# K and q stored twice, row by row in the order of the scores, and loaded with one transfer of 128 partitions per sequence

## The chip, the cores and the metric

The kernel runs on one core of one Trainium2 chip. Its time is the device time of one execution in microseconds (us), and the median of several runs is compared. Every profile is of one execution, with a time of its own.

## What is computed

One decoder layer on x (16 sequences of 100 steps, width 256), with 361 context rows per sequence. Cut to what matters here:

```
x = layernorm(x + mamba(x))                       # stage A: selective scan, width 512, 16 states
q = x @ wq + bq;  k = ctx @ wk + bk;  v = ctx @ wv + bv      # stage B
logits = einsum('bhqd,bhkd->bhqk', heads(q), heads(k)) / 4   # 16 heads of 16 values
attn = softmax(logits + mask * -1e9)
x = layernorm(x + einsum('bhqk,bhkd->bhqd', attn, heads(v)) @ wo + bo)
x = layernorm(x + moe(x))                         # stage C: 8 experts, 2 per row
```

The scores are asked for in more precision than one matmul of the fast number format (float32r) gives. So q and K are each split in a high part and a rest ("low"), and one matmul with 64 contracted rows (16 values of a head, four times: high and low of q against high and low of K) makes the scores of one head.

## The kernel before, in words

`program` runs three stages one after the other, each a block in which every engine has its own list of instructions and waits on semaphores. Stage A works on four quads of four sequences (400 columns), stage B on one sequence at a time, stage C on tiles of 128 rows.

**The way of K.** For each sequence TensorE makes K transposed in two halves of 128 rows (`keys`, line 1670; o is 0 or 1) from the context `ctxT`. ScalarE copies the high part to `k_sb` (`copy_k`, line 1440), VectorE writes the low part (`low_k`, line 1587). SyncE stores both parts of a half as 128 rows of 361 values into the DRAM tensor `k_parts` (`store_k`, line 1350: four transfers of 180.5 KB per sequence). `load_k` (line 1358) waits until all four have landed (`k_stored`) and loads them into `k4`, whose 128 partitions are two heads (u) times four slots (m: which part) times 16 values, with 8 head pairs side by side on each. It takes eight transfers, each into 16 partitions, 128 rows of 361 values apiece, so that each part is loaded twice.

**The way of q.** At a quad's end `store_q` (line 270) stores the two parts of q to `q_parts` with two transfers of 400 KB. `load_q` (line 1340) loads one sequence's 100 columns into `q4`, with eight transfers of 50 KB into 16 partitions each.

**Order on SyncE's queue.** Instructions stand in program order, and a wait holds what is behind it. In stage B's `lead`: load q of sequence 0; store K of sequence 0, load it; store K of sequence 1; store q of the last quad, which is made inside stage B; wait until all of q has landed (line 1375, `q_stored`). Then `body` for each sequence b: load the context of sequence b + 2 (`load_contexts`, line 1154), q and K of sequence b + 1, one slice of the experts' W1 (512 KB), and store K of sequence b + 2 when its halves are there.

**Order on TensorE in `lead`** (line 1763): keys of sequence 0, projections of the last quad, values of sequence 0, keys of sequence 1, transposes, `first_scores` of sequence 0 (line 1756: waits for its K and q), and only then the last quad's queries. In `body` (line 1784) each of four steps has four heads' scores (line 1692), transposes of the probabilities (line 1705) and the product with V (line 1719). In steps 1 and 2 stand the keys of sequence b + 2 (they wait for its context, `ctx_loaded`), at the end of step 3 the first scores of sequence b + 1.

The constants: DC = 2 halves, PARTS = 4 slots, HD = 16 values per head, PAIRS = 8 head pairs, KEYS = 361, KEYS_EVEN = 362.

Of the kernel before, what the change touches and what calls it, by code (L numbers as in the profile page):

```python
# [19 lines left out]
F32 = mybir.dt.float32  # L20
# [145 lines left out]

class QuadEnd:
# [4 lines left out]
    def __init__(self, pr, ctx, tag, first, shared, x1, x1T, q_sb, q_parts, q_stored, ident, eps, uses):  # L172
# [3 lines left out]
        self.q_parts, self.q_stored = q_parts, q_stored  # L176
# [83 lines left out]
    def copy_q(self, act, q, o):  # L260
        k = q - self.first
        if k >= 1 and o == 0:
            act.wait_ge(self.q_stored, 32 * k)
# [215 lines left out]
def stage_a(pr, x1, shared, q_parts, q_stored, bc_rows, ident, xe, y_rows, cleared, wb_loaded, ctx_loaded):  # L479
# [7 lines left out]
    with ExitStack() as ctx:  # L487
# [123 lines left out]
        end = QuadEnd(pr, ctx, "quad", 0, shared, x1, x1T, q_sb, q_parts, q_stored, ident, eps, uses)  # L611
# [4 lines left out]
        def _(sp):  # L616
# [66 lines left out]
            sp.wait_ge(q_stored, 32 * (QUADS - 1))  # L683
# [493 lines left out]
def stage_b(pr, x1, shared, q_parts, q_stored, k_parts, ident, lg, w1, w1_loaded, w_loaded, ctx_loaded, route, cleared,  # L1177
# [8 lines left out]
    with ExitStack() as ctx:  # L1186
# [9 lines left out]
        k_sb = sb("k_sb", [P, 2, DC, KEYS], F32R)  # L1196
# [101 lines left out]
        end = QuadEnd(pr, ctx, "last", QUADS - 1, shared, x1, shared.last_x1T, shared.last_q_sb, q_parts, q_stored,  # L1298
# [28 lines left out]
        STORES = DC * 2 * 16  # L1327
        SPREADS = 2 * PARTS * 16
        Q_LOADS = 2 * PARTS * 16
# [9 lines left out]
        def _(sp):  # L1339
            def load_q(seq, s, b):  # L1340
                wait(sp, s_full, seq.count(HEADS))
                alone(sp)
                for u in range(2):
                    for m, part in enumerate((0, 0, 1, 1)):
                        at = u * PARTS * HD + m * HD
                        sp.dma_start(q4[at:at + HD, s].bitcast(F32),
                                     q_parts[part, u * P:(u + 1) * P, bass.ds(b * STEPS, STEPS)]
                                     .rearrange("(t r) n -> r t n", r=HD)).then_inc(q_loaded[s], 16)

            def store_k(seq, s, name, o, before):  # L1350
# [16 lines left out]
            def lead(seq):  # L1367
# [7 lines left out]
                sp.wait_ge(q_stored, 32 * QUADS)  # L1375
# [28 lines left out]
        def _(pool):  # L1404
            pool.memset(v[:, :, :, :, 1].rearrange("p s n m r -> p (s n m) r"), 0.0).then_inc(consts, 1)
            pool.memset(eps[:], EPS).then_inc(consts, 1)
            pool.memset(k4[:, :, :, KEYS:].bitcast(F32), 0.0).then_inc(consts, 1)
# [27 lines left out]
        def _(act):  # L1435
# [4 lines left out]
            def copy_k(seq, name, o, stored):  # L1440
# [3 lines left out]
                act.activation(k_sb[:, 0, o], seq.bank(f"{name}K{o}")[:, 0:KEYS], ACT.Identity, bias=bk[:, o:o + 1]  # L1444
# [70 lines left out]
        def _(dve):  # L1515
# [71 lines left out]
            def low_k(seq, name, o, before):  # L1587
                dve.wait_ge(k_high, seq.count(DC, before + o + 1))
                ins = dve.scalar_tensor_tensor(out=k_sb[:, 1, o], in0=seq.bank(f"{name}K{o}")[:, 0:KEYS],
                                               scalar=bk[:, o:o + 1], in1=k_sb[:, 0, o].bitcast(F32),  # L1590
# [616 lines left out]
def program(nc, dram, out):  # L2207
    pr = Program(nc, dram)
    with ExitStack() as ctx:
# [8 lines left out]
        q_parts = nc.dram_tensor("q_parts", (2, D, TOKENS), F32, kind="Internal").ap()  # L2218
        k_parts = nc.dram_tensor("k_parts", (2, 2, D, KEYS), F32, kind="Internal").ap()
# [4 lines left out]
        stage_a(pr, x1, shared, q_parts, q_stored, bc_rows, ident, xe, y_rows, cleared, wb_loaded, ctx_loaded)  # L2224
# [3 lines left out]
        stage_b(pr, x1, shared, q_parts, q_stored, k_parts, ident, lg, w1, w1_loaded, wb_loaded, ctx_loaded,  # L2228
# [47 lines left out]
```

## Time and profile before

| | us |
|---|---|
| median of 3 runs | 1184.64 |
| lowest and highest run | 1184.38 and 1197.42 |
| the profiled execution | 1192.02 |
| its span, first to last instruction | 1190.0 |
| stage A (rough, from the span's start) | 0 to 481 |
| stage B | 481 to 894 |
| stage C | 894 to 1190 |

In the profile, PE is TensorE's matmuls, PEld its weight loads, DVE VectorE, ACT ScalarE, POOL GpSimd, SP SyncE; a q behind an engine's name is its sequencer, which issues transfers. Times in a window or a timeline count from the span's start. "DMA share" is the mean busy share of the core's 16 DMA engines, and it can pass 1 since the packets of one engine overlap. [...] "[2.18 <-DMA k<-k_parts]" at a row's end says that the engine stood idle for 2.18 us until the transfer from k_parts to k had landed.

### The profile page before, as it was taken

To read this page: it belongs to the slowest core of one execution; us is meant where nothing else is said; L and a number is where in the kernel's file an instruction comes from. 1 tells how busy PE (TensorE), PEld (TensorE's weight loads), DVE (VectorE), ACT (ScalarE), POOL (GpSimd) and SP (SyncE) were. 2 spreads that over 40 slices of the span, in tenths; PEclk is the share of its full clock that TensorE was granted. 3 is DMA by queue.
4 is the path that set the end of the run, shared out by engine and by line. 5 is a ranking of instruction groups with operands and counts; after the bars stand their busy time and mean duration, and the time that the engine had idled before them with its cause. 6 is when DMAs were issued, how large, how long until landed. Compare 5 with 4: busy or idle time off the path is not lost. (4 is left out here: it accounts for less than half of the span.)

```text
span 1190.0 us, 19339 instructions
## 1 busy us (share of the span) xinstructions
PE 981.0 (82%) x5792; PEld 673.6 (57%) x5793; DVE 771.4 (65%) x1632; ACT 542.6 (46%) x1402; POOL 524.3 (44%) x337
## 2 busy tenths in 40 slices
PE   6677668787887877789998999899772999999987
PEld 2333334343433433446666666666552999999975
DVE  4487989897999788357777788687754222222215
ACT  3447534853675354246555566455530332222222
POOL 0568886899789998000000000045044333333420
PEclk9599898988988988978888899799765999999997
DMA  3800353234204400679878989969916111111114
GB/s 100 283 5 14 111 194 108 68 138 142 83 16 193 121 0 28 112 146 180 141 160 153 156 165 170 161 124 215 230 28 212 32 35 35 35 35 35 35 37 161
DMA packets 103957, 130.99 MB, mean 110 GB/s; under 512 B 32408, under 2 KB 95276, under 8 KB 103772
## 3 DMA queue, kind: packets, MB, share of 16 engines
q1 hardware_dynamic: 94828, 118.22, 42.3%
q0 software_dynamic: 3584, 7.51, 2.0%
q10 hardware_dynamic: 5488, 4.57, 1.2%
q8 instruction: 27, 0.44, 0.2%
q14 instruction: 30, 0.25, 0.1%
HBM read 94.74 MB, written 35.52 MB: 109 GB/s over the span
## 5 line engine op out<-in xcount | busy, mean ns | idle before, releaser
L1099 PE MATMUL y_ps<-hb,ident 128*128 128x400 f32 x512 | 223.8, 574 | 109.4 <-POOL hb L723 99.2
L715 POOL TENSOR_TENSOR hb<-w,Bs 128x1600 f32<-128x1600 f32 x64 | 230.0, 3595 | 45.6 <-DVE w L995 41.5
L1099 PEld LDWEIGHTS y_ps<-hb,ident 128*128 128x128 f32 x512 | 102.3, 213 | 219.7 <-POOL hb L723 135.9
L841 ACT ACTIVATE dA<-w,decay 128x400 f32<-128x400 f32 x256 | 141.9, 587 | 156.8 <-DVE hb L971 107.7
L1461 ACT ACTIVATE w<-w,nmx 100x361 f32<-100x361 f32 x256 | 150.7, 590 | 118.3 <-DVE nmx L1550 118.3
L1537 DVE CUSTOM_DVE_ANT_0 w<-s_ps,early 100x361 f32<-100x361 f32 x256 | 126.3, 530 | 46.1 <-PE s_ps L1692 42.5
L723 POOL TENSOR_TENSOR hb<-hb,Cs 128x800 f32<-128x800 f32 x64 | 127.1, 1986 | 62.2 <-DVE hb L963 62.0
L2025 ACT ACTIVATE hT<-hT_ps,b1c 128x128 f32<-128x128 f32 x256 | 69.5, 382 | 174.5 <-PE hT_ps L2168 174.5
L1416 POOL COPY early<-inv 100x256 f32<-100x256 f32 x16 | 6.4, 400 | 296.1 <-DVE inv L1558 296.1
L2168 PEld LDWEIGHTS hT_ps<-xTt,early 128*128 128x128 f32 x1024 | 120.6, 194 | 3.5 <-issue 1.9
L2168 PE MATMUL hT_ps<-xTt,early 128*128 128x128 f32 x1024 | 121.1, 277 | 1.3 <-DVE xTt L2091 1.3
L963 DVE TENSOR_TENSOR_SCAN dA<-dA,hb 128x800 f32<-128x800 f32 x64 | 116.1, 1814 | 8.5 <-ACT dA L841 8.5
L963 DVE TENSOR_TENSOR_SCAN hb<-dA,hb 128x800 f32<-128x800 f32 x64 | 115.9, 1811 | 5.1 <-POOL hb L715 3.8
L2179 PE MATMUL y_ps_c<-w,hT 128*128 x512 | 115.9, 379 | 0.8 <-DVE y_sb L2111 0.8
L2179 PEld LDWEIGHTS y_ps_c<-w,hT 128*128 128x128 f32 x512 | 94.8, 190 | 12.8 <-issue 1.2
L1705 PE MATMUL t_ps<-ident,w 100*128 100x100 f32 (+1 forms) x768 | 95.0, 281 | 1.7 <-ACT w L1461 1.1
L1996 POOL DMA_INDIRECT y_rows<-y_sb,y_slot x32 | 31.4, 980 | 144.4 <-DVE y_sb L2116 144.4
L1705 PEld LDWEIGHTS t_ps<-ident,w 100*128 100x128 f32 (+1 forms) x768 | 83.2, 171 | 15.5 <-issue 10.7
L1692 PE MATMUL s_ps<-k,q 64*100 64x362 f32 x256 | 68.0, 445 | 21.1 <-DVE mx L1537 13.3
L2111 DVE TENSOR_TENSOR y_sb<-y_ps_c,b 128x256 f32<-128x256 f32 x32 | 13.6, 425 | 102.3 <-PE y_ps_c L2179 102.3
L1545 DVE COPY w<-t_ps 128x400 f32<-128x400 f32 x128 | 67.8, 569 | 4.1 <-PE t_ps L1705 2.9
L971 DVE TENSOR_TENSOR hb<-dA,Cs 128x800 f32<-128x800 f32 x64 | 63.5, 992 | 4.4
(282 smaller groups left out, 1400.4 us busy)
## 6 DMA issues: line engine op xcount, KB each, us to landing
k<-k_parts SPq DMA_DIRECT2D x128, 180.5 KB, 7.4
Bs<-bc_rows SPq DMA_DIRECT2D x16, 800.0 KB, 4.7
Cs<-bc_rows SPq DMA_DIRECT2D x16, 800.0 KB, 6.5
k_parts<-k_sb SPq DMA_DIRECT2D x64, 180.5 KB, 5.9
w<-in_L_ffn_W SPq DMA_DIRECT2D x16, 512.0 KB, 11.8
xe<-zeros SPq DMA_DIRECT2D x8, 935.2 KB
q<-q_parts SPq DMA_DIRECT2D x128, 50.0 KB, 2.6
early<-in_ctxT SPq DMA_DIRECT2D x16, 361.0 KB, 3.9
```

The costliest lines, as they stand in the source:

```text
L715: pool.tensor_tensor(hb[:, V % HB_RING:V % HB_RING + 2], du[:, q % 2, half(gp)].unsqueeze(1).to_broadcast(shape), Bs[:, n:n + 2].unsqueeze ...
L723: pool.tensor_tensor(hb[:, V % HB_RING], hb[:, V % HB_RING], Cs[:, n].unsqueeze(1).to_broadcast([P, HALF, QT]), ALU.mult).then_inc(hc_pool, 1)
L841: ins = act.activation(dA[V % 2][:, i * QT:(i + 1) * QT], delta[:, q % 2, g], ACT.Exp, scale=decay[:, g, n:n + 1])
L963: dve.tensor_tensor_scan(h if by_pool(V) else decays, decays, h, 0.0, ALU.mult, ALU.add).then_inc(scan_done, 1)
L1099: ins = pe.matmul(y_ps[i][:, 0:QT], ident[:], hb[:, V % HB_RING, i], start=False, stop=(n == STATES - 1))
L1461: ins = act.activation(prob[:, j % 2, h], prob[:, j % 2, h], ACT.Exp, bias=nmx[:, j % 2, h:h + 1], accum_out=rsum[:, s, head_of(j, h):head ...
L1537: dve.tensor_tensor_reduce(prob[:, j % 2, h], s_ps[h % 2][0:STEPS, 0:KEYS], mask[:], 1.0, -3.0e38, ALU.add, ALU.max, mx[:, j % 2, h:h + 1] ...
L1692: pe.matmul(s_ps[u][0:STEPS, 0:KEYS_EVEN], q4[rows, s, at], k4[rows, s, at], start=True, stop=True).then_inc(s_full, 1)
L1705: ins = pe.transpose(t_ps[n][0:rows, h * STEPS:(h + 1) * STEPS], prob[:, (j + 1) % 2, h, at:at + rows], ident[0:STEPS, 0:STEPS])
L2025: ins = act.activation(hT[:, s, f], hT_ps[s][f // 4][:, (f % 4) * P:(f % 4 + 1) * P], ACT.Gelu, bias=b1c[:, s, f:f + 1])
L2168: ins = pe.matmul(hT_ps[s][f // 4][:, (f % 4) * P:(f % 4 + 1) * P], w1_tile[:, s, c, f * P:(f + 1) * P], xTt[:, s, c], start=(c == 0), sto ...
L2179: ins = pe.matmul(y_ps[:, 0:D], hT[:, 1 - s, c], w2[:, bass.ds(e, 1), c, :].rearrange("p a d -> p (a d)"), start=(c == 0), stop=(c == FC - 1))
```

## The change

K's and q's DRAM tensors are laid out as the scores read them, one row set for each of the four slots, and each part is written twice. `k4` is then one contiguous run of 2896 values for each of 128 partitions. KEYS becomes 362 columns in `k_sb` (the last one is zeroed at the start), so that a load covers whole rows.

Per sequence K goes from four stores and eight loads to eight stores and one load of 1448 KB; q from eight loads to one of 400 KB. Per quad q goes from two stores to eight of 200 KB. A store takes 128 partitions of SBUF in the order (t, r), 8 head pairs by 16 values, and writes DRAM rows whose outer dimension is t, of size 8. The waits count the new numbers of transfers; no wait is added or moved.

```diff
     def store_q(self, sp, q):
         for o in range(DC):
             self.uses.wait_freed(sp, ("q", q, o))
-        for part in range(2):
-            sp.dma_start(self.q_parts[part, :, q * QT:(q + 1) * QT].rearrange("(c p) t -> p c t", p=P),
-                         self.q_sb[:, part].bitcast(F32)).then_inc(self.q_stored, 16)
+        for o in range(DC):
+            for again in range(2):
+                for part in range(2):
+                    rows = self.q_rows[o, again if part == 0 else 2 + again][:, :, q * QT:(q + 1) * QT]
+                    sp.dma_start(rows.rearrange("r t n -> t r n"), self.q_sb[:, part, o].bitcast(F32)
+                                 ).then_inc(self.q_stored, 16)
...
-                for u in range(2):
-                    for m, part in enumerate((0, 0, 1, 1)):
-                        at = u * PARTS * HD + m * HD
-                        sp.dma_start(q4[at:at + HD, s].bitcast(F32),
-                                     q_parts[part, u * P:(u + 1) * P, bass.ds(b * STEPS, STEPS)]
-                                     .rearrange("(t r) n -> r t n", r=HD)).then_inc(q_loaded[s], 16)
+                rows = q_rows.rearrange("u m r t n -> (u m r) t n")
+                sp.dma_start(q4[:, s].bitcast(F32), rows[:, :, bass.ds(b * STEPS, STEPS)]).then_inc(q_loaded[s], 16)
...
-                for part in range(2):
-                    sp.dma_start(k_parts[s, part, o * P:(o + 1) * P], k_sb[:, part, o].bitcast(F32)).then_inc(k_stored, 16)
+                for again in range(2):
+                    for part in range(2):
+                        sp.dma_start(k_rows[s, o, 2 * again + part].rearrange("r t k -> t r k"),
+                                     k_sb[:, part, o].bitcast(F32)).then_inc(k_stored, 16)
 
             def load_k(s, stored):
                 sp.wait_ge(k_stored, stored)
-                for u in range(2):
-                    for m, part in enumerate((0, 1, 0, 1)):
-                        at = u * PARTS * HD + m * HD
-                        sp.dma_start(k4[at:at + HD, s, :, 0:KEYS].bitcast(F32),
-                                     k_parts[s, part, u * P:(u + 1) * P].rearrange("(t r) k -> r t k", r=HD)
-                                     ).then_inc(k_loaded[s], 16)
+                sp.dma_start(k4[:, s].bitcast(F32), k_rows[s].rearrange("u m r t k -> (u m r) t k")
+                             ).then_inc(k_loaded[s], 16)
...
-        q_parts = nc.dram_tensor("q_parts", (2, D, TOKENS), F32, kind="Internal").ap()
-        k_parts = nc.dram_tensor("k_parts", (2, 2, D, KEYS), F32, kind="Internal").ap()
+        q_rows = nc.dram_tensor("q_rows", (DC, PARTS, HD, PAIRS, TOKENS), F32, kind="Internal").ap()
+        k_rows = nc.dram_tensor("k_rows", (2, DC, PARTS, HD, PAIRS, KEYS_EVEN), F32, kind="Internal").ap()
```

The first place is SyncE's queue at the start of stage B, where K of sequence 0 is stored and loaded. A row is a line of the kernel, the transfer (out<-in, the shape it carries), and what it waits for. Before:

```order
L1346 DMA q<-q_parts 16x8x100 x8
L1356 DMA k_parts<-k_sb 128x361 [waits misc_b_free0]
L1356 DMA k_parts<-k_sb 128x361
L1356 DMA k_parts<-k_sb 128x361 [waits misc_b_free1]
L1356 DMA k_parts<-k_sb 128x361
L1363 DMA k<-k_parts 16x8x361 [waits k_stored]
L1363 DMA k<-k_parts 16x8x361 x7
```

and with the change:

```order
L1350 DMA q<-q_rows 128x8x100
L1359 DMA k_rows<-k_sb 8x16x362 [waits misc_b_free0]
L1359 DMA k_rows<-k_sb 8x16x362 x3
L1359 DMA k_rows<-k_sb 8x16x362 [waits misc_b_free1]
L1359 DMA k_rows<-k_sb 8x16x362 x3
L1364 DMA k<-k_rows 128x2896 [waits k_stored]
```

The order is the same; eight stores stand where four stood, and one load of 128 partitions where eight of 16 stood.

The second place is SyncE's queue a little later, from the stores of the last quad's q to the loads of sequence 1, with the wait for all of q at the head of the context load. Before:

```order
L274 DMA q_parts<-w 128x2x400 [waits last_free1,last_free0]
L274 DMA q_parts<-w 128x2x400
L1156 DMA early<-in_ctxT 128x2x361 [waits misc_b_full,q_stored]
L1346 DMA q<-q_parts 16x8x100 x8
L1363 DMA k<-k_parts 16x8x361 [waits k_stored]
L1363 DMA k<-k_parts 16x8x361 x7
L1387 DMA w<-in_L_ffn_W 128x1024
```

and with the change:

```order
L280 DMA q_rows<-w 8x16x400 [waits last_free1,last_free0]
L280 DMA q_rows<-w 8x16x400 x7
L1162 DMA early<-in_ctxT 128x2x361 [waits misc_b_full,q_stored]
L1350 DMA q<-q_rows 128x8x100
L1364 DMA k<-k_rows 128x2896 [waits k_stored]
L1387 DMA w<-in_L_ffn_W 128x1024
```

The context of sequence 2 still stands behind the wait for q, now behind eight stores and not two, and the loads of sequence 1 behind it are two and not sixteen.

## Rows read from the trace of the kernel before

**Rows 1.** A stretch: us; busy of PE, PEld, DVE, ACT, POOL; clock, DMA share, GB/s
```profile
640.00:680.00 40.00, 36.35 (x350) 25.78 (x350) 32.52 (x110) 24.59 (x80) 2.17 (x4) 0.95 0.87 164
```

**Rows 2.** Waits of PE, 481 to 580: us in total, times, longest
```profile
PE s_ps L1692 <- DMA k<-k_parts: 7.0, 3, 4.3
```

**Rows 3.** Timeline of stage B's start: start, us, engine, line, what, [idle before]
```profile
499.73 0.85 PE L198 MATMUL t_ps<-ident,x 100*128 100x100 f32 x8
504.83 0.49 PE L1692 MATMUL s_ps<-k,q 64*100 64x362 f32 x2 [4.25 <-DMA k<-k_parts]
505.25 4.51 PE L207 MATMUL t_ps<-w 128*128 128x400 f32 x8
510.43 0.63 DVE L233 SCALAR_TENSOR_TENSOR w<-t_ps,w 128x400 fp32r<-128x400 f32 x1 [0.85 <-ACT w L266]
518.86 2.77 PE L1676 MATMUL misc_b<-early 128*128 128x361 f32 x4
532.91 0.41 PE L1692 MATMUL s_ps<-k,q 64*100 64x362 f32 x2 [2.18 <-DMA k<-k_parts]
```

**Rows 4.** SyncE's transfers in the same stretch: start, time to issue, line, transfer
```profile
486.46 3.04 SPq L1356 DMA_DIRECT2D k_parts<-k_sb  x4
491.60 3.63 SPq L1363 DMA_DIRECT2D k<-k_parts  x8
500.01 2.02 SPq L1356 DMA_DIRECT2D k_parts<-k_sb  x4
511.14 0.92 SPq L274 DMA_DIRECT2D q_parts<-w  x2
514.80 0.37 SPq L1156 DMA_DIRECT2D early<-in_ctxT  x1
```

**Rows 5.** Queue 1 in 487 to 492 (K's stores): packets, MB, share of 16 engines
```profile
q1 hardware_dynamic: 576, 0.74, 42.1%
```

**Rows 6.** The same of 492 to 504, in which K of sequence 0 is loaded
```profile
DMA packets 1269, 1.64 MB, mean 137 GB/s; under 512 B 133, under 2 KB 1269, under 8 KB 1269
q1 hardware_dynamic: 1269, 1.64, 103.5%
```

**Rows 7.** The same of 512 to 515 (q's stores), and a landing there in us
```profile
q1 hardware_dynamic: 544, 0.82, 73.5%
early<-in_ctxT SPq DMA_DIRECT2D x1, 361.0 KB, 3.4
```

**Rows 8.** The same of 133 to 145: two broadcasts in rows of 6400 B, with landing
```profile
q1 hardware_dynamic: 288, 1.64, 37.7%
Cs<-bc_rows SPq DMA_DIRECT2D x1, 800.0 KB, 6.8
```

**Rows 9.** The same of 481 to 486.5, in which q of sequence 0 is loaded
```profile
q1 hardware_dynamic: 1152, 0.41, 32.8%
```

**Rows 10.** A stretch in which only `clear` (line 658, 116 partitions) keeps DMA busy
```profile
190.00:200.00 10.00, 8.05 (x30) 4.65 (x29) 9.62 (x13) 2.91 (x5) 5.86 (x3) 1.00 0.27 82
```

**Rows 11.** SyncE in stage B's later bodies; stores of twelve sequences apart, first and last
```profile
543.79 6.52 SPq L1356 DMA_DIRECT2D k_parts<-k_sb  x4
552.72 0.41 SPq L1156 DMA_DIRECT2D early<-in_ctxT  x1
557.82 3.65 SPq L1363 DMA_DIRECT2D k<-k_parts  x8
...
820.98 6.99 SPq L1356 DMA_DIRECT2D k_parts<-k_sb  x4
```

**Rows 12.** TensorE in the body behind them: keys and the next first scores
```profile
563.76 2.77 PE L1676 MATMUL misc_b<-early 128*128 128x361 f32 x4
576.72 0.41 PE L1692 MATMUL s_ps<-k,q 64*100 64x362 f32 x2
```

**Rows 13.** SyncE's stores of q at the end of a quad in stage A
```profile
248.27 0.92 SPq L274 DMA_DIRECT2D q_parts<-q_sb  x2
279.53 0.32 SPq L645 DMA_DIRECT2D Bs<-bc_rows  x1
```

More of the change, by code:

```diff
@@ L164, with __init__ @@
 EARLY = DC * 2 * INNER + 2 * DC * QT + G * QT
+Q_STORES = DC * 2 * 2 * 16
 class QuadEnd:
-    def __init__(self, pr, ctx, tag, first, shared, x1, x1T, q_sb, q_parts, q_stored, ident, eps, uses):
+    def __init__(self, pr, ctx, tag, first, shared, x1, x1T, q_sb, q_rows, q_stored, ident, eps, uses):
         self.first, self.x1, self.x1T, self.q_sb, self.ident, self.eps, self.uses = (
@@ L175, in __init__ @@
         self.yz, self.w_out, self.wq, self.bq = shared.yz, shared.w_out, shared.wq, shared.bq
-        self.q_parts, self.q_stored = q_parts, q_stored
+        self.q_rows, self.q_stored = q_rows, q_stored
         self.stat = pr.sb(ctx, "stat_" + tag, [STEPS, QS, 6])
@@ L262, in copy_q @@
         if k >= 1 and o == 0:
-            act.wait_ge(self.q_stored, 32 * k)
+            act.wait_ge(self.q_stored, Q_STORES * k)
         task = ("q", q, o)
@@ L476, in dispatch, with stage_a @@
         self.send(pool, s)
-def stage_a(pr, x1, shared, q_parts, q_stored, bc_rows, ident, xe, y_rows, cleared, wb_loaded, ctx_loaded):
+def stage_a(pr, x1, shared, q_rows, q_stored, bc_rows, ident, xe, y_rows, cleared, wb_loaded, ctx_loaded):
     nc, dram = pr.nc, pr.dram
@@ L609, in wait_freed @@
             of(task).wait_freed(eng, task)
-        end = QuadEnd(pr, ctx, "quad", 0, shared, x1, x1T, q_sb, q_parts, q_stored, ident, eps, uses)
+        end = QuadEnd(pr, ctx, "quad", 0, shared, x1, x1T, q_sb, q_rows, q_stored, ident, eps, uses)
         block = ctx.enter_context(nc.Block())
@@ L682, in _ @@
             end.store_q(sp, QUADS - 2)
-            sp.wait_ge(q_stored, 32 * (QUADS - 1))
+            sp.wait_ge(q_stored, Q_STORES * (QUADS - 1))
             sp.wait_ge(wb_loaded, 16 * NUM_WB)
@@ L1195, in stage_b @@
         eps = sb("eps_b", [P, 1])
-        k_sb = sb("k_sb", [P, 2, DC, KEYS], F32R)
+        k_sb = sb("k_sb", [P, 2, DC, KEYS_EVEN], F32R)
         k4 = sb("k4", [P, 2, PAIRS, KEYS_EVEN], F32R)
@@ L1297, in stage_b @@
         uses = Uses(t_ps[0:2], last_full, last_free, {task: i for i, task in enumerate(last_tasks)})
-        end = QuadEnd(pr, ctx, "last", QUADS - 1, shared, x1, shared.last_x1T, shared.last_q_sb, q_parts, q_stored,
+        end = QuadEnd(pr, ctx, "last", QUADS - 1, shared, x1, shared.last_x1T, shared.last_q_sb, q_rows, q_stored,
                       ident, eps, uses)
@@ L1325, in alone @@
             eng.sem_inc(met[eng.engine], 1)
-        STORES = DC * 2 * 16
-        SPREADS = 2 * PARTS * 16
-        Q_LOADS = 2 * PARTS * 16
+        STORES = DC * 2 * 2 * 16
+        SPREADS = 16
+        Q_LOADS = 16
         def half_spreads(seq):
@@ L1374, in lead @@
                 end.store_q(sp, QUADS - 1)
-                sp.wait_ge(q_stored, 32 * QUADS)
+                sp.wait_ge(q_stored, Q_STORES * QUADS)
             def body(seq, s):
@@ L1406, in _ @@
             pool.memset(eps[:], EPS).then_inc(consts, 1)
-            pool.memset(k4[:, :, :, KEYS:].bitcast(F32), 0.0).then_inc(consts, 1)
+            pool.memset(k_sb[:, :, :, KEYS:].bitcast(F32), 0.0).then_inc(consts, 1)
             route.constants(pool)
@@ L1443, in copy_k @@
                     wait(act, k_stored, stored)
-                act.activation(k_sb[:, 0, o], seq.bank(f"{name}K{o}")[:, 0:KEYS], ACT.Identity, bias=bk[:, o:o + 1]
+                act.activation(k_sb[:, 0, o, 0:KEYS], seq.bank(f"{name}K{o}")[:, 0:KEYS], ACT.Identity, bias=bk[:, o:o + 1]
                                ).then_inc(k_high, 1)
@@ L1588, in low_k @@
                 dve.wait_ge(k_high, seq.count(DC, before + o + 1))
-                ins = dve.scalar_tensor_tensor(out=k_sb[:, 1, o], in0=seq.bank(f"{name}K{o}")[:, 0:KEYS],
-                                               scalar=bk[:, o:o + 1], in1=k_sb[:, 0, o].bitcast(F32),
+                ins = dve.scalar_tensor_tensor(out=k_sb[:, 1, o, 0:KEYS], in0=seq.bank(f"{name}K{o}")[:, 0:KEYS],
+                                               scalar=bk[:, o:o + 1], in1=k_sb[:, 0, o, 0:KEYS].bitcast(F32),
                                                op0=ALU.add, op1=ALU.subtract)
@@ L2223, in program @@
         bc_rows = nc.dram_tensor("bc_rows", (2, 2 * STATES, QT), F32, kind="Internal").ap()
[L2224 removed]
+        stage_a(pr, x1, shared, q_rows, q_stored, bc_rows, ident, xe, y_rows, cleared, wb_loaded, ctx_loaded)
         w2 = pr.sb(ctx, "w2", [P, EXPERTS, WIDTH // P, D])
@@ L2227, in program @@
         route = Route(pr, ctx, x1, lg, xe, shared.rows[0:STEPS])
-        stage_b(pr, x1, shared, q_parts, q_stored, k_parts, ident, lg, w1, w1_loaded, wb_loaded, ctx_loaded,
+        stage_b(pr, x1, shared, q_rows, q_stored, k_rows, ident, lg, w1, w1_loaded, wb_loaded, ctx_loaded,
                 route, cleared, w2, w2_loaded)
```

2 lines of the change are left out of this document (1 added, 1 removed).

## The prediction, made before the changed kernel had run

> **What bounds the kernel now.** The change touches only SyncE's transfers, so I first looked at where anything waits for one. The busy time by stretches shows stage B bound by TensorE: 36.35 of 40 us busy from 640 to 680, while the 16 DMA engines stand at a share of 0.87 [rows 1]. A DMA share that high invites the belief that stage B waits for DMA. The table of waits says otherwise: TensorE waits for K's load three times, 7.0 us in all [rows 2], at 504.83 (4.25 us), at 532.91 (2.18) and once more for what is left of 7.0, 0.6 us [rows 3]. All three lie at stage B's start, where K of sequences 0, 1 and 2 is made and needed at once. From the fourth sequence on no wait for a transfer stands on TensorE. So what relief of DMA can give directly is 7.0 us, 0.6% of the time, and the rest of the work is to see what the doubled stores cost, and where.
>
> **Removed.** The loads of K went to 16 partitions each, 128 packets of 1444 B per transfer. From 492 to 504 the 16 engines were busy 103.5% of 12 us, 198.7 us in sum, on 1269 - 133 = 1136 such packets: at most 175 ns each, 137 GB/s [rows 6]. One transfer of 128 partitions moves 1448 KB. Its nearest rows are the two broadcasts of 800 KB, 128 partitions and 6400 B a packet: 37.7% of 12 us on 16 engines is 72.4 us for 256 packets, 283 ns each, or 22.6 B/ns and engine [rows 8]. 90.5 KB per engine at that rate take 4.0 us. What lies around the packets I take from the context load of 361 KB, which landed 3.4 us after its issue [rows 7], of which 16 packets per engine at 66 ns (next part) are 1.1: 2.3 us. So K lands **6.4 us** after the issue; before, it was 504.8 - 491.6 = 13.2 us [rows 3, 4]. From both sides: 4.0 us, the packets alone, and 13.2 if one large transfer were no faster than eight; I stay with 6.4, since both of its parts are measured on transfers of 128 partitions. SyncE also issues one load and not eight (3.63 us before [rows 4]), and the same for q.
>
> **Added: the stores.** A K store packet costs 66 ns: 42.1% of 5 us on 16 engines is 33.7 us, for 4 transfers of 128 rows [rows 5]. For q's stores (1600 B) it is 73.5% of 3 us on 16, 35.3 us for 512 packets, 69 ns [rows 7]. The number of packets doubles, to 1024 for a sequence's K and 1024 for a quad's q. What decides is over how many engines they are spread. A store's DRAM side now has an outer dimension of 8, where it had 128. The trace has one kind of transfer with an outer size that 16 does not divide: the zeros of `clear`, 116 partitions. With nothing else in flight the DMA share stands at 0.27 and 82 GB/s [rows 10], a quarter of the engines, and 116 has no larger divisor up to 16 than 4. I take 8 engines for an outer size of 8, at the same 66 and 69 ns, since in [rows 10] the few engines lose no speed of their own (82 / 4 = 20.5 B/ns each, 1444 / 66 = 21.9).
>
> [...] By a flat doubling over 16 engines, the sum below would be 1179.
>
> So K's stores of one sequence take 128 x 66 = 8.4 us on their 8 engines, and q's 128 x 69 = 8.8.
>
> **The path at stage B's start, step by step.** The first store is issued at 486.46 [rows 4]; packets start about 1 us later, end at 487.5 + 8.4 = 495.9, and are seen 0.9 us after (before: some 2 us around the packets in all, the last store being issued at 486.46 + 3.04 - 0.4 = 489.1 and all seen at 491.6 [rows 4]). The load is issued at 496.8 and lands at 503.2. TensorE asks from 499.73 + 0.85 = 500.6 and got K at 504.83 [rows 3]: **1.6 us gained** of 4.25.
>
> Everything up to the last quad's q follows TensorE: its low part ended at 511.06 [rows 3], now at 509.5. Now the engines are in use: the load until 501.8, then K of sequence 1 (issued from 500.0 [rows 4]) until 510.2. So q's packets run from 510.5 to 519.3, and SyncE sees all of q at 520.2. Before it was 514.8, when the context of sequence 2 was issued behind that wait [rows 4]. That is what is late next: the context now lands at 520.2 + 3.4 = 523.6. TensorE wanted it at 518.86 [rows 3] - 1.6 = 517.3 and stands for **6.3 us**, behind it in its queue the transposes, scores and values of the body. It is then 523.6 - 518.9 = 4.7 us later than before.
>
> Behind the context come one load of q and one of K, issued by 521; K of sequence 1 lands by 528. TensorE needs it at 532.91 - 2.18 + 4.7 = 535.4 [rows 3]. So the waits of 2.18 and 0.6 us are gone, and 4.7 - 2.8 = **1.9 us late** is what remains. TensorE's clock I leave out of the sum: its idle stretch only moves, from 500 to 517.
>
> **In the later bodies.** Per sequence, engines 0 to 7 carry 8.4 us of K stores, 4.0 of K's load, 1.8 of q's (28.9 us for 1024 packets is 28 ns each [rows 9], 64 per engine), 1.1 of context and 1.4 of W1 (32 KB at 22.6 B/ns): 16.7 us. Twelve sequences take 820.98 - 543.79 = 277.2 us, 23.1 each [rows 11]. It fits. The order in time too: with K's second half issued from 549.5, the last two issues of the 6.52 us [rows 11], and its packets over by 555, the load may be issued at 556 (before 557.82 [rows 11]) and lands by 563, for scores at 576.72 [rows 12]. The context is issued at 552.7 and lands by 558, for keys at 563.76 [rows 11, 12]. Cost and gain: nothing, as long as those 5 us and more of cover stand. In stage A, q's stores at 248.27 push the next broadcast by some 3 us of issue and 9 of packets, and the last broadcast of that set goes out at 279.53 anyway, since it waits for the quad's last units [rows 13]; nothing.
>
> **The sum.** 1192.0 (the profiled execution) - 1.6 + 6.3 - 2.8 = 1193.9. The profiled execution is 7.4 us over the median of the runs, 1184.64, so for a median I expect 1186.6, rounded **1187**.
>
> **Rivals.**
> *The stores spread over 16 engines, or the context is in time.* K's stores are then bound by issue (0.45 us each), stored by 492.5, K lands at 498.9 and the whole 4.25 us go; q is stored by 512.8, the context lands at 516.3, where TensorE comes at 514.6: 518.86 - 516.3 = 2.5 gained, then 2.8: 1184.6 - 5.3 = **1179**. Against it speaks [rows 10].
>
> *Slower than before: the 8 engines saturate.* A store packet must then cost more than (23.1 - 8.3) / 128 = 116 ns. Then each body of stage B waits for its context or its K. The bound from above is the 175 ns of a load to 16 partitions [rows 6], and a store's engine now reads 16 neighbouring partitions. If two engines halve each other's rate (132 ns), a body costs 16.9 + 8.3 = 25.2, 2.1 us more, 27 us over 13 bodies; at the start K lands at 510.9 (6 late), q is stored at 545 and the context lands at 549, 30 late, less 2.8. Together 1184.6 + 54 = **1239**. For it: only the form of the transfers. Against it: the clears, with 4 engines at full speed.
>
> [...]
>
> *Same mechanism as mine, but slower packets,* 85 to 100 ns: at 100, q is stored about 12 us later and the total is **1199**.
>
> *The relief frees the inside of stage B.* No wait there names a transfer. It would need TensorE's clock to be better throughout; 1160 or less.
>
> **Chances.** My path 0.56 (1183 to 1192), 16 engines or hidden 0.19 (1179), slower packets 0.13 (1199), saturation 0.09 (1239), freed inside 0.03. The runs of before themselves lie between 1184.4 and 1197.4. Leaving out saturation, the freed inside and the far ends gives a range of **1177 to 1200**. A difference under 2% (24 us) is about what a measurement of this kernel can't tell from none: faster 0.03, same 0.87, slower 0.10.
>
> **What the changed profile would show.** DMA share from 640 to 680 down from 0.87 to some 0.55. K's load landing in 6 to 7 us. The first wait for it 2.6 us and not 4.25, the other two gone. A new wait of the keys for the context, once, about 6 us, near 517: this is the step I am least sure of. If it is absent, and the first wait too, the stores use 16 engines. If waits for K or context stand in every body, the stores saturate their engines. I'd be wrong altogether if stage B became shorter without a named wait shrinking.

## The result, and the profile after

The median went from 1189.87 to **1183.94 us** (20 runs each), a quotient of 0.9950. The ratio given here and in the table below is 0.9921, 95% interval 0.9896 to 0.9947: it is taken from the fast runs alone (those within 1.5% of the fastest of their kernel), so it is not the quotient of the two medians. By either the kernel is 0.5 to 0.8% faster, inside the forecast range, but with the other sign than the forecast, which had the kernel 2 us slower. The profiled execution of the changed kernel took 1183.48 us, its span 1181.5.

PE's waits from 481 to 580, as in [rows 2] (engine, line, what it waited for: us in total, times, longest):

```profile
PE misc_b L1676 <- DMA early<-in_ctxT: 7.6, 1, 7.6
PE s_ps L1692 <- DMA k<-k_rows: 3.4, 1, 3.4
```

The wait for K is left once, and the keys wait for the context. The timeline of SyncE's transfers and of the two waiting matmuls (columns as in [rows 3, 4]) shows why:

```profile
483.62 6.62 SPq L1359 DMA_DIRECT2D k_rows<-k_sb  x8
494.92 0.35 SPq L1364 DMA_DIRECT2D k<-k_rows  x1
501.09 0.41 PE L1692 MATMUL s_ps<-k,q 64*100 64x362 f32 x2 [3.35 <-DMA k<-k_rows]
507.46 7.23 SPq L280 DMA_DIRECT2D q_rows<-w  x8
519.47 0.39 SPq L1162 DMA_DIRECT2D early<-in_ctxT  x1
522.70 2.77 PE L1676 MATMUL misc_b<-early 128*128 128x361 f32 x4 [7.59 <-DMA early<-in_ctxT]
534.57 0.41 PE L1692 MATMUL s_ps<-k,q 64*100 64x362 f32 x2
```

K's stores are seen 11.3 us after the first issue, its load lands within 6.2, and q's stores hold the context back by 12.0 us. The scores at 534.57 wait for nothing. The DMA share from 640 to 680 fell from 0.87 [rows 1] to 0.66 (columns as in [rows 1], where the clock is the share of TensorE's full speed that it was granted):

```profile
640.00:680.00 40.00, 35.97 (x381) 25.17 (x379) 32.98 (x111) 25.26 (x82) 2.17 (x4) 1.00 0.66 211
```

Two stretches are compared below. The **lead** runs from SyncE's first load of q in stage B (478.5) to TensorE's first transposes at line 1745 (554.4), which end the first sequence. From there on a **body** is the time from one such transpose to the next. The lead took 75.9 us, against 72.1 in the profile of before. The nine bodies behind it took 7.6 us less, and bodies 11 to 13 took 60.5 us, where before had 63.3. So this profile's lead lost and its bodies won. The nine bodies of before, and then of after:

```profile
553.50:753.70 200.20, 186.38 (x1748) 131.17 (x1746) 155.56 (x515) 117.14 (x378) 9.76 (x18) 0.90 0.89 161
```

```profile
554.40:747.00 192.60, 176.00 (x1748) 124.34 (x1746) 155.34 (x516) 117.63 (x380) 9.78 (x18) 0.96 0.63 200
```

The same 1748 matmuls take 10.4 us less busy time, at a mean clock of 0.96 and not 0.90. No wait of TensorE names a transfer in either stretch, but for the last 0.6 us for K in that of before.

### The profile page after: what moved, and what is told of

Same layout as the page of the kernel before. It is cut to its first block and busy times, and to the rows that moved or that the text cites. A ratio compares the mean times of both kernels' runs of the same rounds, so it can differ in the third digit from the quotient of the medians.

```text
span 1181.5 us, 19123 instructions
## 1 busy us (share of the span) xinstructions
PE 965.3 (82%) x5792; PEld 665.2 (56%) x5793; DVE 770.5 (65%) x1632; ACT 542.3 (46%) x1402; POOL 524.2 (44%) x337
## 5 line engine op out<-in xcount | busy, mean ns | idle before, releaser
L2179 PEld LDWEIGHTS y_ps_c<-w,hT 128*128 128x128 f32 x512 | 94.9, 190 | 12.7 <-issue 1.2
L1705 PE MATMUL t_ps<-ident,w 100*128 100x100 f32 (+1 forms) x768 | 91.1, 274 | 2.0 <-ACT w L1461 1.1
L1705 PEld LDWEIGHTS t_ps<-ident,w 100*128 100x128 f32 (+1 forms) x768 | 79.8, 165 | 15.5 <-issue 10.5
L1692 PE MATMUL s_ps<-k,q 64*100 64x362 f32 x256 | 66.0, 429 | 18.2 <-DVE mx L1537 14.1
```

What stands on the lines that cost most here:

```text
L1705: ins = pe.transpose(t_ps[n][0:rows, h * STEPS:(h + 1) * STEPS], prob[:, (j + 1) % 2, h, at:at + rows], ident[0:STEPS, 0:STEPS])
L2179: ins = pe.matmul(y_ps[:, 0:D], hT[:, 1 - s, c], w2[:, bass.ds(e, 1), c, :].rearrange("p a d -> p (a d)"), start=(c == 0), stop=(c == FC - 1))
```

## Experiments

Each median stands beside that of the kernel before on the same chip. A second copy of the unchanged kernel came out at 0.9955 of its twin, so a ratio within half a per cent of 1 says little by itself. "Loads" is the form of K's loads in the bodies behind the lead. The last three columns, in us, are of one profile each: the lead, bodies 1 to 9, and bodies 11 to 13 (body 10 between them holds other work and takes 33.3 us in every profile).

| kernel | loads | median us | before, same chip | ratio [95%] | lead | 1-9 | 11-13 |
|---|---|---|---|---|---|---|---|
| before, first profile | 8 narrow | 1189.87 | | | 72.1 | 200.2 | 63.3 |
| e5 before again | 8 narrow | 1188.27 | 1192.84 | 0.9955 [0.9922, 0.9988] | 78.7 | 194.0 | 66.6 |
| e7 before, K ahead of q | 8 narrow | 1193.28 | 1192.84 | 0.9994 [0.9963, 1.0025] | 76.0 | 197.0 | 62.5 |
| e2 q's part alone | 8 narrow | 1195.05 | 1189.03 | 1.0063 [1.0028, 1.0099] | 81.9 | 195.3 | 62.5 |
| after | 1 wide | 1183.94 | 1189.87 | 0.9921 [0.9896, 0.9947] | 75.9 | 192.8 | 60.5 |
| e6 after again | 1 wide | 1180.64 | 1187.57 | 0.9976 [0.9934, 1.0017] | 75.6 | 186.7 | 60.1 |
| e1 K's part alone | 1 wide | 1176.32 | 1189.03 | 0.9924 [0.9881, 0.9967] | 68.7 | 186.7 | 59.9 |
| e3 context first | 1 wide | 1181.37 | 1189.03 | 0.9951 [0.9916, 0.9987] | 75.5 | 189.1 | 59.9 |
| e4 more traffic | 1 wide | 1222.30 | 1189.03 | 1.0284 [1.0236, 1.0333] | 80.1 | 220.4 | 67.5 |
| e8 K alone, 2 copies | 1 wide | 1178.64 | 1192.84 | 0.9872 [0.9831, 0.9912] | 68.5 | 194.9 | 62.5 |
| e9 16 engines | 1 wide | 1176.41 | 1192.84 | 0.9837 [0.9793, 0.9882] | 68.8 | 195.0 | 62.5 |
| e10 K alone, 16 engines | 1 wide | 1171.61 | 1187.57 | 0.9892 [0.9852, 0.9932] | 63.2 | 193.1 | 59.9 |
| e11 16 engines, context first | 1 wide | 1170.80 | 1187.57 | 0.9903 [0.9870, 0.9935] | 63.3 | 191.9 | 60.1 |
| e12 16 engines, narrow | 8 narrow | 1183.73 | 1187.57 | 0.9985 [0.9949, 1.0022] | 69.0 | 196.3 | 64.2 |
| e13 as e11, control | 1 wide | 1170.33 | 1187.15 | 0.9849 [0.9822, 0.9876] | 64.5 | 192.8 | 60.1 |
| e14 as e11, narrow | 8 narrow | 1179.64 | 1187.15 | 0.9930 [0.9903, 0.9957] | 65.2 | 196.8 | 66.6 |
| e15 as e11, 8 wide | 8 wide | 1176.62 | 1187.15 | 0.9838 [0.9779, 0.9897] | 68.8 | 197.3 | 60.0 |

**One part alone.** K's part with q as before (e1), and q's with K as before (e2). In e1, `store_q` and `load_q` are those of before; in e2, `store_k` and `load_k` are.

> K in the new way, q as before (two stores of 400 KB per quad, eight loads). Theory START (only waits at stage B's start count; the later bodies differ by chance): q is stored over all engines again, so the wait of the keys for the context (7.6 us in the changed kernel) goes; the first wait for K stays at about 3.4 us and the other two go. 3.7 us faster than before, 1186. Theory TRAFFIC (TensorE's granted clock in the later bodies hangs on the DMA traffic beside them): the DMA share there falls from 0.85 to some 0.65 as in the changed kernel, so the later bodies gain another 8 to 10 us: about 1177, and more bodies of 20.4 to 20.9 us than before.

> q in the new way, K as before. Both theories: K's first wait stays at 4.3 us, q's eight stores hold the context back by some 7 us, the second and third wait for K vanish behind that. START: 4 us slower than before, 1194. TRAFFIC: the DMA share in the later bodies falls little (q's loads alone), so the same 1194, with bodies as in the kernel before.

PE's waits for transfers in stage B, of e1 and then of e2:

```profile
PE s_ps L1693 <- DMA k<-k_rows: 3.3, 1, 3.3
PE misc_b L1677 <- DMA early<-in_ctxT: 0.2, 1, 0.2
```

```profile
PE s_ps L1694 <- DMA k<-k_rows: 7.9, 3, 5.5
PE misc_b L1678 <- DMA early<-in_ctxT: 7.7, 1, 7.7
```

The context's wait belongs to q's doubled stores, and the fall of K's waits to K's new loads. In e2 all three waits for K stayed, where two were expected to vanish. Against about 75.6 us, the mean of three leads with the old kernel (72.1, 78.7, 76.0), K's part shortens the lead by 7 us and q's lengthens it by 6: together nothing, which is what after shows (75.9, 75.6). The medians add up too. K's part is 12.7 us faster than before and q's 6.0 us slower, 6.7 us faster in sum; the whole change gained 5.9 (after) and 6.9 (e6). Of e1's 12.7 us the lead holds about 7, so by this estimate some 6 lie behind it, where the prediction had put nothing. e2's median is what both theories said, e1's is near TRAFFIC's. q's loss of 0.6% is little more than the half per cent between two copies of one kernel.

**The context ahead of q's wait** (e3): SyncE loads the context of sequence 2 right behind K of sequence 0.

```diff
                         load_k(s, STORES)
+                        load_next(seq, 0, 2)
...
-                if seq.makes(2):
+                if seq.makes(2) and not first(seq):
```

> The changed kernel, but the context of sequence 2 is loaded in the lead behind K's first load, ahead of q's stores and of the wait for them. START and TRAFFIC alike: the 7.6 us wait goes, K of sequence 1 lands at 527 and TensorE comes for it at 527; 7 us faster than the changed kernel, 1177. A rival (a wait moved is not a wait lost): K of sequence 1, which stays behind the wait for q, takes over, and less than 3 us are gained, 1181 or more.

```profile
PE s_ps L1696 <- DMA k<-k_rows: 4.7, 2, 3.8
PE misc_b L1680 <- DMA early<-in_ctxT: 3.9, 1, 3.9
```

The rows are PE's waits from 481 to 580. The wait of 7.6 us for one context became 0.9 for the second K and 3.9 for the next context, and the lead stayed at 75.5. The rival was right. What q's stores cost lies on SyncE's queue as a whole: whatever stands behind them is late.

**More traffic** (e4): after, with five copies of a context from DRAM to DRAM in every body but the first.

```diff
+                    if not first(seq):
+                        wait(sp, extra_done, seq.count(5 * 16, -5 * 16))
+                        for i in range(5):
+                            sp.dma_start(extra[i][:, 0:KEYS], dram["ctxT"][i]).then_inc(extra_done, 16)
```

> The changed kernel with five extra copies of 361 KB from DRAM to DRAM in each later body, in rows of 1444 B, which nobody waits for. START: no change against the changed kernel, 1184. TRAFFIC: the DMA share is back at 0.85 or more and the later bodies are as in the kernel before, 8 to 10 us slower: 1192 to 1194.

It took 1222.3 us, ratio 1.0284 [1.0236, 1.0333], with ten waits for contexts, 33.3 us in all. It is 38 us over after's median above; some 25 of the 33.3 us are waits that after did not have. They are most of the loss, and the run can't tell the rest, traffic or clock, from them. It shows what a late context costs in each body, and that after has no room for this much.

**The unchanged kernel again, and with K loaded ahead of q** (e5, e7). In e7, each body loads K of the next sequence first and q behind it.

```diff
                 if seq.makes(1):
+                    wait(sp, s_full, seq.count(HEADS))
+                    alone(sp)
+                    load_k(1 - s, seq.count(STORES, 2 * STORES))
                     load_q(seq, 1 - s, seq.count(1, 1))
-                    load_k(1 - s, seq.count(STORES, 2 * STORES))
```

> The kernel before once more, for a second profile of it beside the others on one chip. If the number of its later bodies that hold a stretch at TensorE's lower clock (5 of the first 8 in its first profile, 2 in the changed kernel's, 0 and 1 in those with K alone changed and with the context first) is chance from execution to execution, this profile may show 0 to 2 as well; if it belongs to the kernel, 4 or more.

> The kernel before, but in each body K's eight loads are issued ahead of q's eight, so K of sequences 1 and 2 lands 3.7 us earlier. The same traffic. START and TRAFFIC: the waits of 2.2 and 0.6 us vanish and nothing else: 2.8 us faster than before, ratio 0.998. Theory SEED (a wait for K in the first bodies lets TensorE's clock fall, and the later bodies inherit it): the later bodies keep the upper clock as in the changed kernel, 10 us or more faster, ratio 0.991.

e5's K waits were 9.6 us and its lead 78.7: the first profile's 72.1 was the short one of three. Its nine bodies held four over 21.2 us, the first profile's five: by the test set ahead, this would belong to the kernel, but after's two profiles had three and none. In e7 one wait for K was left (6.8 us), and the time changed by nothing that can be measured; SEED's 0.991 did not come. Its bodies are as long as those of before, so the order of these two loads is not what makes them long.

**K's part with two copies in DRAM per body** (e8), the copies as in e4, two and not five.

> K alone changed (0.9924 of before), with two extra copies of 361 KB from DRAM to DRAM in each later body, which nobody waits for and which leave the contexts in time. START and SEED: no change against K alone, 0.992. TRAFFIC: DMA share in the later bodies up from 0.69 to about 0.8, some bodies at the lower clock again, 4 to 6 us slower, 0.997.

The ratio was 0.9872 [0.9831, 0.9912], where TRAFFIC said 0.997 and e1 had 0.9924: the copies cost nothing that the times show. One profile did have longer bodies than e1's, 194.9 us against 186.7; e9 below has the same ones without copies.

**Stores over 16 engines** (e9): the columns of wq and wk are laid in DRAM in another order, so that a half of K comes out with partitions in the order of the rows. A store then has 128 rows on both sides. q's stores change in the same way, and wq and wk with their biases are loaded in two transfers each and not twelve.

```diff
-                        sp.dma_start(k_rows[s, o, 2 * again + part].rearrange("r t k -> t r k"),
+                        sp.dma_start(k_rows[s, o, 2 * again + part].rearrange("r t k -> (r t) k"),
```

> The changed kernel with the columns of wq and wk laid out in the order (value, pair), so that K's and q's rows come out of TensorE in the order of the DRAM rows: each store has 128 partitions on both sides. If the stores of the changed kernel ran on 8 engines: K is stored 5 us earlier after the first issue (6 us and not 11.3), TensorE's first wait for K (3.4 us) goes and the one for the context falls from 7.6 to some 2 us; 9 us faster than the changed kernel, ratio about 0.985. If they ran on 16 already: nothing changes, 0.992.

K's stores in flight, first after from 487 to 493, then e9 from 484 to 490 (columns as in [rows 1], the last two being DMA share and GB/s):

```profile
487.00:493.00 6.00, 6.00 (x30) 4.79 (x29) 2.97 (x12) 0.00 (x0) 0.00 (x0) 1.00 0.52 175
```

```profile
484.00:490.00 6.00, 6.00 (x27) 4.53 (x27) 2.74 (x8) 0.15 (x1) 0.00 (x0) 0.95 0.93 223
```

Half of the engines, and nearly all of them, but not twice the bytes per second: 223 and not 175 GB/s. By engine time, a packet over 512 B took 97 ns in e9 (93.3% of 6 us, 923 packets) and 69 in after. So K's stores are seen after 9.4 us in e9 (482.71 to 492.11), where 6 had been expected; in e10 and e11 below, with stores of the same form, it was 7.5 and 8.3. Why a packet costs more there wasn't traced. q's stores are seen after 8.5 us (502.78 to 511.30). The first K wait is 1.1 us, the context's 4.1, the lead 68.8. Eight engines cost 7 us of the lead (75.9 against 68.8). e8 and e9 have nearly the same bodies (194.9 and 195.0, each of the nine within 0.1 us), although the copies of e8 put the DMA share from 640 to 680 at 0.76, where e9's is 0.54; plain traffic does not explain a body's length.

**Both gains together** (e10: K's part with 16 engines, q as before; e11: e9 and the context first).

> K's change alone, with the columns of wk in such an order that a store of K has 128 rows on both sides; q as before the change. Two effects that were measured apart should add up here: q's old two stores keep the context of sequence 2 in time (with K alone changed the lead took 68.7 us, where the whole change takes 75.9), and 16 engines bring K of sequence 0 some 2 us sooner (its wait was 1.1 us with 16 engines and 3.0 to 3.4 us with 8). Theory that the two gains are apart: lead 66 to 67 us, ratio 0.98 to 0.985. Rival, that both act on the same idle time of TensorE: lead 68 to 69 us, ratio as with K alone, 0.987 to 0.992.

> K and q stored over 16 engines, and the context of sequence 2 loaded ahead of the wait for all of q. With 16 engines the keys still waited 4.1 us for that context. If the wait for q is what holds it, this wait is gone and the lead is 3 to 4 us shorter than with 16 engines alone (65 to 66 us, ratio 0.98). Rival: as in the experiment that made this move with 8 engines, the wait only moves to sequence 1's K or sequence 3's context, and the lead stays at 68 to 69 us.

Both have a lead of 63 us, without a wait for the context over 0.4 us; here, with the stores shorter, moving the context did not only move the wait. Both medians, 1171.6 and 1170.8 us, are 9 and 10 below the changed kernel's 1180.6 on the same chip, and 16 and 17 below the 1187.6 of before. They beat both kernels. Both leads are shorter than either theory said; the ratios to before, 0.989 and 0.990, are above the 0.98 to 0.985 expected, and the quotients of the medians are 0.987 and 0.986. e10 needs none of q's doubled stores.

**The form of K's loads in the bodies** (e12 on e9; e14 and e15 on e11, with e13 as their control), and after once more (e6).

```diff
+                for i in range(2 * PARTS):
+                    if wide:
+                        sp.dma_start(k4[:, s, i].bitcast(F32), rows[:, i]).then_inc(k_loaded[s], 16)
+                    else:
+                        at = slice(i * HD, (i + 1) * HD)
+                        sp.dma_start(k4[at, s].bitcast(F32), rows[at]).then_inc(k_loaded[s], 16)
```

In the lead all three use the wide form (eight transfers, one per head pair); behind it e12 and e14 use the other (16 partitions each), e15 the wide one.

> K and q stored over 16 engines, but K loaded in the later bodies by eight transfers into 16 partitions each, as before the change; in the lead by eight transfers of 128 partitions each. The lead should be near that of 16 engines (69 us). Theory that the loads into 16 partitions cost the later bodies something (they are the one thing that all kernels with 335 to 341 us there share): later bodies 6 to 8 us longer than with 16 engines and wide loads, ratio 0.99. Rival, that the lengths of the bodies differ by TensorE's clock in each execution and not by the loads: no difference to the kernel with 16 engines that holds over 12 runs, ratio 0.984.

> The changed kernel a second time, for a second profile of it. If what its first profile showed belongs to the kernel: lead 75 to 77 us with one wait of the keys for the context of 7 to 8 us, later bodies 325 to 331 us and few of them at 23 us. If the short later bodies were that execution's own: later bodies 335 to 340 us.

> The kernel with stores over 16 engines and the context ahead of q, once more, as the control of the two that follow: one load of K for each sequence. Its median was 1170.8 us; expected again 1169 to 1173 us, with TensorE's mean granted clock near 0.905.

> The control, but K is loaded in the later bodies by eight transfers into 16 partitions each (in the lead by eight of 128 partitions). Theory that the narrow loads cost the later bodies time through TensorE's clock: 6 to 8 us over the control (1177 to 1179 us), mean granted clock lower by 0.006 to 0.01, no new wait for a transfer. Rival, that the difference of the kernel with narrow loads was its longer lead and chance: within 2 us of the control.

> The control, but K is loaded by eight transfers of 128 partitions each, one per pair of heads: as many packets and transfers as the eight narrow ones, none of them narrow. If the narrowness is what costs (loads into few partitions), it is within 2 us of the control. If the number of packets or of transfers costs, it is as slow as the kernel with narrow loads, 6 to 8 us over the control.

e6 bore out what was expected if after's profile belonged to the kernel: lead 75.6 us, one wait of the keys for the context of 7.7, and later bodies even shorter (323.8 us, where after had 330.4 and before 340.6).

e14's six runs lie from 1177.4 to 1184.1 us, e13's from 1166.4 to 1172.4. **Eight narrow loads cost 9.3 us over one wide load** in the median, on one chip, with the same stores and order and with leads 0.7 us apart. e12 agrees: it is 12.9 us over e11, of which the longer lead is 5.7. Against e9's, its later bodies were 3 us longer in the profiles (337.4 and 334.3), not the 6 to 8 expected. The mean granted clock over the runs is 0.900 in e14 and 0.906 in e13. The time of e15 stays open: its eight runs reach from 1158.0 to 1185.9 us, so they tell neither that eight wide loads are as good as one nor that they are as bad as narrow ones. Its trace, below, does tell more.

Where the 9 us went is partly named. From 640 to 680, e13, then e14, then e15 (columns as in [rows 1]):

```profile
640.00:680.00 40.00, 35.96 (x377) 25.24 (x375) 32.91 (x109) 25.75 (x84) 2.18 (x4) 1.00 0.58 196
```

```profile
640.00:680.00 40.00, 37.40 (x351) 26.14 (x350) 31.70 (x106) 23.12 (x74) 1.86 (x4) 0.92 1.02 192
```

```profile
640.00:680.00 40.00, 36.91 (x351) 26.14 (x350) 31.71 (x106) 23.76 (x76) 1.96 (x4) 0.91 0.59 196
```

The bytes per second are alike; the engines are busy 1.02 of the time for them in e14 and not 0.58 or 0.59. It is the narrowness that keeps the engines busy and not a number. e14's loads move as many packets as e13's, 128 for each sequence, of 11.6 KB. e15 has as many transfers as e14 and more packets, not the same number as expected: 1024 of 1448 B, 6909 packets of all kinds in this window against 4469. In that queue others now wait. PE's waits from 560 to 895 in e14; e13 has no such row there:

```profile
PE misc_b L1730 <- POOL early L1417: 5.6, 2, 3.8
PE s_ps L1693 <- DMA k<-k_rows: 2.7, 2, 1.8
PE misc_b L1677 <- DMA early<-in_ctxT: 0.2, 1, 0.2
```

The first row is the way that was not seen ahead. TensorE's transposes at line 1730 wait for GpSimd's copy at line 1417, and GpSimd stands in program order behind its own work: in the bodies from 760 on it copies rows of x and sends them to the experts (`dispatch`, two indirect transfers per sequence), and waits before each copy until an earlier pair has landed. GpSimd's wait for those from 740 to 895, and their landing in the transfers of 760 to 860 (the last number, us), in e13:

```profile
POOL early L466 <- DMA xe<-early,route_slot: 2.2, 2, 1.7
xe<-early,route_slot POOLq DMA_INDIRECT x23, 3.0
```

and in e14:

```profile
POOL early L466 <- DMA xe<-early,route_slot: 17.3, 3, 8.5
xe<-early,route_slot POOLq DMA_INDIRECT x18, 8.4
```

and in e15:

```profile
POOL early L466 <- DMA xe<-early,route_slot: 1.1, 1, 1.1
xe<-early,route_slot POOLq DMA_INDIRECT x20, 3.4
```

The same rows in the unchanged kernel, with TensorE's wait:

```profile
POOL early L460 <- DMA xe<-early,route_slot: 12.9, 4, 5.4
xe<-early,route_slot POOLq DMA_INDIRECT x18, 6.7
PE misc_b L1729 <- POOL early L1416: 2.0, 1, 2.0
```

and GpSimd's wait in after:

```profile
POOL early L466 <- DMA xe<-early,route_slot: 5.2, 2, 3.0
```

GpSimd waited 11.6 to 17.3 us in all six profiles with narrow loads, and 1.1 to 7.7 in all ten with wide ones (e4 left out). TensorE's wait for GpSimd's copy was 2.0, 2.9, 0.6, 0, 2.4 and 5.6 us in the six, and absent in the ten. Bodies 11 to 13 hold this: 64.3 us in the mean over the six, 60.6 over the ten. In e14 against e13 it is 6.5 us, the largest part of the 14.1 us between these two profiled executions. A wait at second hand can cost more than itself: behind one of 3.84 us in e14, TensorE's granted clock stood at 0.50 for 10 us:

```profile
824.14 1.18 PE L1730 MATMUL misc_b<-ident,early 100*128 100x100 f32 x4 [3.84 <-POOL early L1417]
824.00:834.00 10.00, 9.86 (x78) 7.03 (x79) 5.06 (x18) 3.75 (x13) 0.77 (x2) 0.50 0.95 162
```

The same follows the waits of 2.0, 2.9 and 2.4 us in before, e5 and e12, with some 3 to 8 us at the lower clock; e14's own shorter wait, 1.7 us at 800.63, has no fall behind it. In e13 and e15 the clock stays at 1.00 through these three bodies, which take 60.1 and 60.0 us.

In bodies 1 to 9 the lengths differ by TensorE's clock. A body of before in which it stays at 1.00 is as short as one of after; the first row is before, the second a window over all nine bodies of e6 (20.7 us each):

```profile
647.60:668.50 20.90, 18.83 (x197) 13.31 (x195) 17.20 (x58) 13.02 (x43) 1.08 (x2) 1.00 0.93 168
```

```profile
553.90:740.40 186.50, 168.70 (x1748) 119.31 (x1746) 154.72 (x516) 117.27 (x380) 9.78 (x18) 1.00 0.65 207
```

In longer bodies the clock stands at 0.50, its lower level, for 3 to 17 us (the 17 in e7, from 555 to 572). In e14 one score matmul (line 1693) took 620 ns in the mean at 0.50, from 632.8 to 646, and 405 at 1.00, from 650 to 680. Bodies over 21.2 us are 26 of 54 in the six profiles with narrow loads, 22 of 90 in the others. In e14, one of them has a cause at hand: TensorE waited 1.80 us for K at 630.30, and then the clock stood at its lower level:

```profile
630.30 0.52 PE L1693 MATMUL s_ps<-k,q 64*100 64x362 f32 x2 [1.80 <-DMA k<-k_rows]
```

```profile
632.60:645.00 12.40, 12.40 (x85) 8.86 (x74) 7.34 (x28) 5.31 (x18) 1.09 (x2) 0.50 1.03 192
```

Most have no such wait ahead of them. Two bodies of before, each with its idle stretch of TensorE (1 us of 2) and what followed:

```profile
581.00:583.00 2.00, 0.97 (x18) 0.83 (x21) 1.87 (x6) 2.00 (x7) 0.00 (x0) 1.00 0.51 111
584.00:590.00 6.00, 6.00 (x20) 4.20 (x21) 3.48 (x12) 2.69 (x9) 0.00 (x0) 0.50 1.11 128
716.60:718.60 2.00, 0.96 (x21) 0.82 (x24) 1.81 (x6) 2.00 (x7) 0.00 (x0) 1.00 0.67 116
719.60:725.60 6.00, 5.90 (x60) 4.16 (x59) 5.18 (x17) 3.61 (x12) 0.00 (x0) 1.00 1.08 131
```

The same idle time, once with a fall of the clock behind it and once without. After itself had three long bodies in one profile and none in the other. Whether narrow loads make them more frequent is not shown: e15, with wide loads and a DMA share of 0.59, took 197.3 us for these nine bodies, as long as e14's 196.8. What a change does to bodies 1 to 9, beyond waits like e14's 2.7 us for K, stays open.

## Why the prediction was wrong, point by point

**What bounds the kernel: the step that failed.** "From the fourth sequence on no wait for a transfer stands on TensorE. So what relief of DMA can give directly is 7.0 us". The first sentence is true of the table of waits and the second doesn't follow. A transfer was late there, and TensorE waited for it at second hand, through GpSimd (2.0 us in the profile of before, with a fall of the clock behind it). The term that the sum put at nothing fails with it: "Cost and gain: nothing, as long as those 5 us and more of cover stand" looked at K's and the context's own landings, not at what else waited in the same queue. e14 against e13 gives 9.3 us to the loads' form alone, with stores over 16 engines; in K's part alone (e1) some 6 of 12.7 us lie behind the lead. Of these the way through GpSimd is shown, and the part in bodies 1 to 9 is not.

**The chance and size of the rival "freed inside".** It had the right place and was put at 1160 or less, with 0.03. Its size in bodies 1 to 9 and 11 to 13 was a few us, not 25. The last sentence of the prediction named this outcome, a stage B shorter without a named wait shrinking, as what would prove it wrong; it did, in part, since GpSimd's wait did shrink.

**Eight engines: right.** The DMA share with nothing but K's stores in flight is 0.52. From 486 to 493, 52.5% of 7 us on 16 engines went to 853 packets over 512 B, 69 ns each; 66 was forecast. That an outer size of 8 halves the share was the author's estimate from the clears (0.27 with 116 partitions [rows 10]), and two more forms bear it out: the share is 0.52 for an outer size of 8 (after, 487 to 493) and 0.93 for 128 rows on both sides (e9, 484 to 490). The traces give the share of all 16 engines together; that it is engines 0 to 7 that carry the stores, as the forecast's sum of 16.7 us per sequence has it, was an estimate too, and no run shows it. The rival with 16 engines had K stored 6 us after the first issue; where 16 engines were in use it took 7.5 to 9.4.

**The terms of the lead.** K's stores were seen after 11.3 us (forecast 10.3), the load was there after 6.2 (6.4), the first wait for K was 3.35 us (2.6), q's stores held the context for 12.0 us (10.7), the context landed in 3.2 (3.4), the keys waited 7.6 us (6.3), and the other two waits were gone. Each term is within 1.3 us. The net of the lead was forecast as 1.9 us late; against the mean of three leads of before (72.1 to 78.7) it is 0 to 0.3, which these profiles can't tell from 1.9. Without q's part, the lead would have gained 7 us (e1).

**Stage A: right.** Stage B's first load of q is issued at 478.5 us in after and 478.3 in e6, 481.4, 473.6 and 479.4 with before.

**Saturation and slower packets: neither came.** No run shows the 132 ns that the rival of 1239 took for two engines that halve each other's rate. That an engine reads 16 neighbouring partitions was worked out from 8 engines for 128, and no trace shows it either. What the runs showed is 69 ns for a packet of K's stores in after (486 to 493), and 97 ns in e9 (484 to 490). The share from 640 to 680 was 0.66, forecast 0.55. Part of the difference is the body's length, 20.9 us where 23.1 was taken: the forecast's own terms, 16.7 us on eight engines and 8.3 on the others, make 0.60 of that. The rest wasn't traced.

**The base.** The forecast of 1187 was worked out from a median of three runs, 1184.64. The 98 runs of before beside the experiments have a median of 1189.2, the 32 of after and e6 one of 1181.9: 7 us. The forecast difference was wrong by 8 to 9 us. That 1183.94 lies only 3 us from 1187 is luck: the base was 5 us too low, and that hid more than half of the error.

## What to carry to other kernels

A transfer that is slower than it need be is not harmless because no wait of the bounding engine names it: follow the waits of every engine that the bounding one waits for, here GpSimd's for its own scatter (17.3 us in e14, 2.2 in e13). When data must be written twice to be read well, price the two halves apart; here one (K's) paid 7 us at the start and some 6 behind it, and the other (q's) cost 6 by standing in front of a load on its queue. Look at the outer size of a store on both sides: K's stores held the engines for 0.52 of the time with one of 8 (after) and for 0.93 with 128 rows on both sides (e9), and the lead went from 75.9 to 68.8 us. Permuting the weights that make the data gave such rows.

## What the runs showed of the hardware

Eight transfers into 16 partitions and one into 128 move K at about the same bytes per second of the core (192 and 196 GB/s from 640 to 680), but hold the engines for 1.02 and 0.58 of the time, and an unrelated scatter then lands after 8.4 and 3.0 us. Eight transfers into 128 partitions (e15) are like the one: 0.59 of the time, 196 GB/s, 3.4 us. So the difference between e13 and e14 is one of the partitions that a load reaches, 128 or 16; e15, with as many transfers as e14 and more packets (6909 and 4469 in that window), speaks against either count.

The same kernel at the same work varies by nearly 2%, along with TensorE's mean granted clock: after's 20 runs go from 1173.4 us at 0.906 to 1195.7 at 0.890. Profiles of two executions of one kernel differ in single bodies (20.7 or 23.2 us) without any difference in waits. So a body's length in one profile is no evidence for a change; counts over many profiles, or a control on the same chip, are.
